# Split all eight pairs of the second interaction layer, stack the far products of two blocks, and fold the bias into the running sum

### What does this kernel compute?

```python
def _cin_layer(h, x0, W, b):
    bsz, H, d = h.shape
    M = x0.shape[1]
    z = jnp.einsum('bhd,bmd->bhmd', h, x0).reshape(bsz, H * M, d)
    out = jnp.einsum('bcd,oc->bod', z, W) + b[None, :, None]
    return jax.nn.relu(out)
out0 = _cin_layer(inputs, inputs, W0, b0)      # 32 x 32 products, 128 outputs
half = LAYER_SIZE[0] // 2
next_hidden = out0[:, :half, :]
direct0 = out0[:, half:, :]
direct1 = _cin_layer(next_hidden, inputs, W1, b1)   # 64 x 32 products, 128 outputs
result = jnp.sum(jnp.concatenate([direct0, direct1], axis=1), axis=-1)
...
h = jnp.concatenate([z, dense_ctx], axis=1)
h = jnp.maximum(h @ W_top1 + b_top1, 0.0)
h = jnp.maximum(h @ W_top2 + b_top2, 0.0)
y = h @ W_top3
```

### What does the change do?

Layer 1's eighth pair is split like the others, with its low part by GpSimd; VectorE makes three low parts a block where it made two, GpSimd five as before. The far products of two blocks are made together: 16 products of two features a block (their two weights are summed), two blocks in 32 rows, three copies of these rows, which give the high part, the low part, and the high part again for the low weights. GpSimd multiplies 96 rows and subtracts 32 rows every second block, ScalarE rounds between, new DMA loads bring the inputs, and TensorE takes one float32r matmul a block (98 rows) with weights that are zero for the other block; layer 0's bias is two rows of ones. The bias matmul of layer 1 goes: VectorE takes the maximum with minus the bias, and the sum starts at 16 times the bias. The turn of a later block's features stands ahead of the second layer-0 pair on TensorE, and on ScalarE its copy comes after pair 4's rounding. GpSimd's gathers run in another rhythm, eight of them ahead of the first block.

```diff
-    POOLED, BYDVE, PLAIN = "low by GpSimd", "low by VectorE", "plain"
+    STACK = 3 * Q + 2
+    FAR_LOADED = 16 * 6
+
+
+    POOLED, BYDVE = "low by GpSimd", "low by VectorE"
     PAIRS = [(0, 0, POOLED), (0, 2, BYDVE), (0, 4, POOLED), (0, 6, POOLED),
-             (1, 0, BYDVE), (1, 2, POOLED), (1, 4, POOLED), (1, 6, PLAIN)]
-    SPLIT = [i for i, p in enumerate(PAIRS) if p[2] != PLAIN]
+             (1, 0, BYDVE), (1, 2, POOLED), (1, 4, BYDVE), (1, 6, POOLED)]
+    SPLIT = list(range(len(PAIRS)))
     BY_POOL = [i for i, p in enumerate(PAIRS) if p[2] == POOLED]
     BY_DVE = [i for i, p in enumerate(PAIRS) if p[2] == BYDVE]
     NSP, NPOOL, NDVE = len(SPLIT), len(BY_POOL), len(BY_DVE)
-    PLAIN_K = [way * ZH + k for way, k, kind in PAIRS if kind == PLAIN][0]
...
+        far_x = sb("far_x", [STACK, 2, N])
+        far = sb("far", [3 * Q, N])
+        far_stack = sb("far_stack", [STACK, N], fp32r)
...
+            def load_far():
+
+                for r in range(3):
+                    for half in range(2):
+                        src = bass.AP(scratch, half * Q // 2 * N, [[2 * F * N, 2], [N, Q // 2], [1, N]])
+                        sp.dma_start(far_x[Q * r:Q * r + Q, half, :], src).then_inc(far_loaded, 16)
...
+                    if par == 0:
+
+                        wait(sp, x_stored, 32 * (t + 4))
+                        load_far()
...
+            def far_product(t):
+
+                wait(pool, far_loaded, FAR_LOADED // 2 * (t + 2))
+                wait(pool, far_split, t)
+                nc.gpsimd.tensor_tensor(far[:, :], far_x[0:3 * Q, 0, :], far_x[0:3 * Q, 1, :], op=ALU.mult).then_inc(far_made, 2)
+
+            def far_low(t):
+                wait(pool, far_rounded, t + 2)
+                nc.gpsimd.tensor_tensor(far_stack[0:Q, :], far[0:Q, :],
+                                        far_stack[0:Q, :].bitcast(fp32), op=ALU.subtract).then_inc(far_split, 2)
...
+            AHEAD = BPG - 4
+
+            def gathers_of(c):
+                first = (c - AHEAD) % BPG // 2 * 4
+                return range(first, first + 3) if c % 2 == 0 else range(first + 3, first + 4)
+
+            def group(g, par):
                 for c in range(BPG):
                     t = g * BPG + c
-                    if more and c == 0:
-                        wait(pool, ids_picked, g + 1)
+                    late = c >= AHEAD
+                    more = not (known(g) and g + (2 if late else 1) >= G)
+                    to = par if late else 1 - par
+                    todo = list(gathers_of(c)) if more else []
+                    if more and c == AHEAD:
+
+                        wait(pool, gathered, GATHERED * (g + 2))
+                        pick_ids(g + 2, par)
+                        wait(pool, ids_picked, g + 2)
+                    far_too = c % 2 == 1 and not (known(g) and t == T - 1)
+                    if far_too:
+                        far_product(t + 1)
                     for n, i in enumerate(BY_POOL):
                         low_part(t, i)
-                        if n in (0, 2, 3) and more and f < F:
-                            gather(f, 1 - par, ids_now[:, 1 - par, f:f + 1])
-                            f += 1
+                        if n == 0 and far_too:
+                            far_low(t + 1)
+                        if todo and (n in (0, 3) and c % 2 == 0 or n == 2):
+                            f = todo.pop(0)
+                            gather(f, to, ids_now[:, to, f:f + 1])
...
+            pick_ids(1, 1)
+            pool.wait_ge(ids_picked, 1)
+            for f in range(8):
+                gather(f, 1, ids_now[:, 1, f:f + 1])
+            far_product(0)
+            far_low(0)
...
+            def round_far(t):
+
+                wait(act, far_made, t + 2)
+                wait(act, out0_ready, t)
+                if known(t) and t == 0:
+                    act.wait_ge(ones_set, 1)
+                nc.scalar.activation(far_stack[0:3 * Q, :], far[:, :], ACT.Copy).then_inc(far_rounded, 2)
...
                 round_pair(t, 1)
+                if par == 1 and not (known(t) and t == T - 1):
+                    round_far(t + 1)
                 if not (known(t) and t >= T - 4):
                     stage_block(t + 4, par)
                 round_pair(t, 2)
                 round_pair(t, 3)
+                round_pair(t, 4)
                 if not (known(t) and t >= T - 3):
                     copy_x(t + 3, 1 - par)
-                round_pair(t, 4)
                 round_pair(t, 5)
                 if not (known(t) and t == T - 1):
                     relu0(t + 1)
                 round_pair(t, 6)
+                round_pair(t, 7)
...
-            def far_product(t, par):
-                wait_features(dve, part_of(Z0), t, par)
-                wait(dve, out0_ready, t - 1)
-                nc.vector.tensor_tensor(far[0:Q, par, :], base[0:Q, :], feat[0:Q, par, 1 + Z0, :], op=ALU.mult)\
-                    .then_inc(far_ready, 1)
...
-                nc.vector.scalar_tensor_tensor(a, out1[par][:, :], 0.0, a, op0=ALU.max, op1=ALU.add)\
+                nc.vector.scalar_tensor_tensor(a, out1[par][:, :], b1_minus[:, 0:1], a, op0=ALU.max, op1=ALU.add)\
...
+            nc.vector.tensor_scalar(acc1[:, :], acc1[:, :], b1_sum[:, 0:1], None, op0=ALU.add).then_inc(acc_biased, 1)
...
                     products0(t + 1, 1 - par, 1)
-                    far_product(t + 1, 1 - par)
                 low_part(t, 1)
                 product1(t, par, 3)
                 if not (known(t) and t == 0):
                     pool1(t - 1, 1 - par)
                 product1(t, par, 4)
                 product1(t, par, 5)
+                low_part(t, 4)
                 product1(t, par, 6)
-                low_part(t, 4)
+                product1(t, par, 7)
                 if more:
                     pool0(t + 1)
-                product1(t, par, 7)
+                low_part(t, 6)
...
-                wait(pe, far_ready, t + 1)
-                nc.tensor.matmul(out0[:, :], w0_far_sb[:, :], far[:, par, :], start=False, stop=True)\
+                wait(pe, far_split, t + 2 - par)
+                nc.tensor.matmul(out0[:, :], w0_stack[:, par, :], far_stack[:, :], start=False, stop=True)\
                     .then_inc(out0_ready, 1)
-
-            def bias1(t, par):
-                wait(pe, pooled1, t - 1)
-                nc.tensor.matmul(out1[par][:, :], b1_stack[:, :], ones[:, :], start=True, stop=False)
 
             def by_high(t, par, i):
                 j = SPLIT.index(i)
+                if i == 0:
+                    wait(pe, pooled1, t - 1)
...
-                bias1(t, par)
                 by_high(t, par, 0)
                 if more:
                     layer0(t + 1, 0)
                 by_low(t, par, 0)
                 by_high(t, par, 1)
+                if not (known(t) and t >= T - 3):
+                    turn_features(t + 3, 1 - par)
                 if more:
                     layer0(t + 1, 1)
                     layer0_far(t + 1, 1 - par)
-                if not (known(t) and t >= T - 3):
-                    turn_features(t + 3, 1 - par)
                 by_low(t, par, 1)
-                for i in (2, 3, 4, 5):
+                for i in (2, 3, 4, 5, 6, 7):
                     by_high(t, par, i)
-                    by_low(t, par, i)
-                plain(t, par)
-                by_high(t, par, 6)
-                by_low(t, par, 6, last=True)
+                    by_low(t, par, i, last=(i == 7))
...
+    for block in range(2):
+        for r in range(3):
+            rows = slice(F * r + F // 2 * block, F * r + F // 2 * (block + 1))
+            far[rows, 0, block, :] = w0[:, h, h + F // 2].T
+            far[rows, 1, block, :] = w0[:, h + F // 2, h].T
+        far[3 * F:3 * F + 2, 0, block, :] = x["L0_rec_b0"]
```

More of the change, by code:

```diff
@@ L4, with cin_tower_program @@
 from contextlib import ExitStack
-def cin_tower_program(nc, ids, ident, w0_fwd, w0_rev, w0_far, w1, w1_plain, b1, dense, wt1a, wt1b, bt1, wt2, bt2,
+def cin_tower_program(nc, ids, ident, w0_fwd, w0_rev, w0_far, w1, b1, dense, wt1a, wt1b, bt1, wt2, bt2,
                       wt3, tables, y):
@@ L62, in cin_tower_program @@
         w0_sb = sb("w0_sb", [P, Z0, P])
-        w0_far_sb = sb("w0_far_sb", [2 * Q, P])
-        w1_plain_sb = sb("w1_plain_sb", [P, 2, P])
+        w0_stack = sb("w0_stack", [STACK, 2, P], fp32r)
         w1_high = sb("w1_high", [P, NSP, 2, P], fp32r)
         w1_low = sb("w1_low", [P, NSP, 2, P], fp32r)
[L67 to L70, removed]
+        b1_sb = sb("b1_sb", [P, 1])
+        b1_minus = sb("b1_minus", [P, 1])
+        b1_sum = sb("b1_sum", [P, 1])
         bt1_sb = sb("bt1_sb", [P, J1])
@@ L78, in cin_tower_program @@
         prod0 = sb("prod0", [P, Z0 // 2, 2, N])
-        far = sb("far", [2 * Q, 2, N])
-        prod1 = sb("prod1", [P, 2, N])
+        far_x = sb("far_x", [STACK, 2, N])
+        far = sb("far", [3 * Q, N])
+        far_stack = sb("far_stack", [STACK, N], fp32r)
```

(97 more changed lines are left out.)

### What does the profiler show before the change?

One profiled execution on the slowest core, in us unless ns is written; L12 is line 12 of the kernel. 1 busy time (PEld: TensorE's weight loads), 2 busy tenths in 40 slices (PEclk: granted clock), 3 DMA queues, 4 the chain that ended last, 5 costly groups with the idle time before them and its releaser, 6 DMA issues.

```text
span 2273.3 us, 33826 instructions
## 1 busy us (share of the span) xinstructions
PE 2204.3 (97%) x7512; PEld 1362.7 (60%) x7512; DVE 2026.6 (89%) x1942; ACT 1455.7 (64%) x2081; POOL 1780.7 (78%) x911
## 2 busy tenths in 40 slices
PE   0899999999999999999999999999999999999999
PEld 0466666666666666666666666666666666666665
DVE  0799999999999999999999999999999999999997
ACT  0566666666666666666666666666666666666665
POOL 6588868887788877888778887888778887677673
PEclk9999999999999999999999999999999999999999
DMA  3656556566566565565566565566655665555660
GB/s 87 153 149 161 144 146 162 141 154 160 133 161 158 138 155 155 139 162 155 137 160 151 146 161 142 150 161 145 150 158 139 154 163 135 154 153 134 159 162 0
DMA packets 231372, 330.87 MB, mean 146 GB/s; under 512 B 45681, under 2 KB 78961, under 8 KB 231218
## 3 DMA queue, kind: packets, MB, share of 16 engines
q1 hardware_dynamic: 223154, 322.22, 55.2%
q0 software_dynamic: 8192, 8.40, 2.2%
HBM read 313.66 MB, written 16.78 MB: 145 GB/s over the span
## 4 chain that ended last, share of the span: by engine, by line
PE 96%; POOL 2%; issue 1%; DMA 0%; SPq 0%; ACT 0%; DVE 0%; ACTq 0%; POOLq 0%; DVEq 0%
PE out L584 20%; PE out L601 19%; PE out L610 19%; PE out L603 18%; PE out L617 10%; PE out L590 6%; PE out L595 2%; PE base L575 1%; POOL emb L284 1%; POOL low L280 0%; SPq L232 0%; DMA features_by_row<-turned_x 0%; PE full_ps L697 0%; ACT high L347 0%; PE out L677 0%
## 5 line engine op out<-in xcount | busy, mean ns | idle before, releaser
L280 POOL TENSOR_TENSOR low<-full,high 128x1024 fp32r<-128x1024 f32 x640 | 1524.3, 2392 | 409.0 <-ACT high L347 391.7
L347 ACT ACTIVATE high<-full 128x1024 fp32r<-128x1024 f32 x640 | 671.0, 1048 | 358.5 <-DVE full L464 358.1
L601 PE MATMUL out<-high,w_high 128*128 128x512 f32 x1792 | 773.4, 432 | 3.8 <-ACT high L347 3.8
L464 DVE TENSOR_TENSOR full<-hid,feat 128x1024 f32<-128x1024 f32 x640 | 762.9, 1206 | 0.4 <-ACT hid L353 0.4
L603 PE MATMUL out<-high,w_low 128*128 128x512 f32 x1792 | 708.0, 395 | 0.0
L610 PE MATMUL out<-low,w_high 128*128 128x512 f32 x1792 | 631.2, 433 | 1.3 <-POOL low L280 1.3
L584 PE MATMUL out<-prod,w_sb 128*128 128x512 f32 x1024 | 485.2, 597 | 15.2 <-DVE prod L443 15.2
L474 DVE TENSOR_TENSOR low<-full_ps,high 128x1024 fp32r<-128x1024 f32 x256 | 310.6, 1213 | 158.6 <-ACT high L347 158.6
L601 PEld LDWEIGHTS out<-high,w_high 128*128 128x128 f32 x1792 | 336.7, 188 | 134.7 <-ACT high L347 34.3
L610 PEld LDWEIGHTS out<-low,w_high 128*128 128x128 f32 x1792 | 329.4, 192 | 137.4 <-issue 62.5
L603 PEld LDWEIGHTS out<-high,w_low 128*128 128x128 f32 x1792 | 337.1, 188 | 100.8 <-issue 30.6
(11 more groups left out here) (77 smaller groups left out, 794.9 us busy)
## 6 DMA issues: line engine op xcount, KB each, us to landing
feat<-features_by_row SPq DMA_DIRECT2D x2304, 128.0 KB, 3.2
features_by_row<-turned_x SPq DMA_DIRECT2D x256, 64.0 KB
emb<-in_tbl_dram,ids_now POOLq DMA_INDIRECT x224, 3.7
full<-in_w_dram SPq DMA_DIRECT2D x1, 1024.0 KB, 7.3
emb<-in_tbl_dram,ids_sb POOLq DMA_INDIRECT x32, 2.5
emb<-in_wt_dram SPq DMA_DIRECT2D x1, 512.0 KB, 5.7
w_sb<-in_w_fwd_dram SPq DMA_DIRECT2D x1, 256.0 KB, 3.1
prod<-in_w_rev_dram SPq DMA_DIRECT2D x1, 256.0 KB, 3.0
```

Source lines behind the costliest of these rows:

```text
L280: nc.gpsimd.tensor_tensor(low[:, j, :, :], full[:, BY_POOL.index(i), :, :], high[:, j, :, :].bitcast(fp32), op=ALU.subtract).then_inc(low_ ...
L347: nc.scalar.activation(high[:, j, :, :], src, ACT.Copy).then_inc(high_ready, 1)
L464: nc.vector.tensor_tensor(full[:, n, :, :], hidden, partners, op=ALU.mult).then_inc(full_ready, 1)
L601: nc.tensor.matmul(out1[par][:, :], w1_high[:, j, half, :], high[:, j, half, :], start=False, stop=False)
```

### What were the times without the change?

| | |
|---|---|
| time, median of 3 runs | 2273.49 us (2272.05 to 2273.7) |
| the profiled execution: its time, its span | 2275.12 us, 2273.3 us |
| TensorE (PE) busy | 2204.3 us, 97% |
| VectorE (DVE) busy | 2026.6 us, 89% |
| GpSimd (POOL) busy | 1780.7 us, 78% |
| ScalarE (ACT) busy | 1455.7 us, 64% |
| granted TensorE clock | 0.998 of full speed |

### Faster or slower?

Run time went up by 30.2%.

The changed kernel takes 2958.79 us (median of 4 runs, 2955.86 to 2965.55), against 2273.18 us before: a ratio of 1.3021, 95% interval 1.2998 to 1.3044. It is 686 us slower; the forecast was 2190 us, faster than before.

The account below looks back on a forecast made before the run. TensorE bounded the old kernel at 16.9 us a block; VectorE would bound the new at 16.1, taken as 16.2 with handovers. 128 x 16.2 + 112 (head and tail) + 4 = 2190 us, 2145 to 2235 in 8 cases of 10.

Parts of the forecast that it names:

- 0.1 us for handovers: Per block: with three engines near 16 us some handovers cost, so 16.2 us is taken against VectorE's 16.1.
- The strongest way to be slower: GpSimd's far operations each cost a full low part, plus ScalarE's handover every second block: 17.4 us period, 2340 us; slower 0.05.
- VectorE becomes the bound at 16.1 us: Per block: VectorE's 15.6 us loses the far product (0.67), gains a low part (1.21), and becomes the bound.
- Most of VectorE's wait for ScalarE goes: Most of 158.6 us goes: with the transpose ahead of float32 matmuls, its copy no longer holds up the rounding.
- TensorE needs 15.4 us and GpSimd 15.1: Per block: TensorE falls from 16.9 to 15.4 us; GpSimd's low parts, gathers and 2.4 us of far operations make 15.1.
- TensorE's savings: Per block on TensorE: plain pair split saves 0.36 us, one-pass far product 0.83, dropped bias matmul 0.36.
- The head gets 4 us longer, by eight gathers: Ahead of the first block: eight gathers, partly hidden, add 4 us to the head.

### Why was the prediction wrong?

The main cause of the measured outcome, 2958.79 us for 2273.18 before where 2190 was forecast: the loads that feed the stacked far products have the two blocks as their outermost dimension, and so went through two of the 16 DMA engines (in the trace a mean busy share of the 16 of 0.13 to 0.14, where two are 0.125, and 48 GB/s). They landed 12 us behind their last issue. GpSimd's far product stands ahead of its low parts and waited for them, 13 us in every second block, and TensorE waited 788 us in all for the low parts behind it. With only the order of these loads' dimensions turned, the same bytes landed in 2.2 us and the kernel took 2336.05 us instead of 2958.79 us: 623 of the 686 us lost.

The steps of the prediction:

- **What was in the sum.** The forecast of 2190 us added up the operations of each engine (TensorE 15.4, VectorE 16.1, GpSimd 15.1 us a block) and 0.1 us for handovers. The far inputs' new way through memory had no term at all, and no reason was given for leaving it out: copy, store to memory, wait for the store, six loads, and only then GpSimd. This is the step that failed. In the changed kernel GpSimd starts its product 15.6 us after the first of these loads is issued. Without the far loads in the loop, all else in place, the kernel took 2243.85 us: 715 us lie in this one missing term, the lower clock behind the waits included.
- **The strongest way to be slower** was GpSimd's two far operations at the price of full low parts, with a handover through ScalarE, 2340 us. It was the wrong one: the operations took 1257 and 1269 ns, 2.53 us together for the forecast's 2.4, and with the handover in place and the loads in time a kernel with one VectorE subtraction less had a block in 15.46 us, far below that way's 17.4.
- **A second, smaller cost of the same way.** It also started too late. With the 16 rows as the outermost dimension of the loads, GpSimd still waited 3.4 us in the mean (4.1 at most) in every second block. With the store of the turned features also issued ahead of four feature loads, the first far load was issued 2.1 us earlier behind ScalarE's copy, and the time fell from 2336.05 to 2237.52 us.
- **VectorE becomes the bound at 16.1 us: right in kind, low in size.** With the loads in time it was busy for 395.4 of 400 us and a block took 16.5 us, 0.3 above the forecast's 16.2 and only 0.4 below the 16.96 us of before (983.9 us for 58 blocks). Its own work was 16.3 us a block (98.9% of 16.5) for the forecast's 16.1: the operation that takes the maximum and adds it took 740 ns where it was 669 before, and each multiplication and subtraction 2 to 9 ns more. The 0.3 us make some 40 us of the kernel without far loads in the loop; the other 13 of its 54 us above 2190 lie in the head and the tail (2243.85 less 128 x 16.52 is 129, for 112 + 4). With one of the three subtractions left out of the kernel of 2237.52 us, the time fell by 137 us, to 2100.38 us.
- **Most of VectorE's wait for ScalarE goes: right, once the loads were in time.** It was 158.6 us before, 683 us in the changed kernel, and 1.0 us without far loads in the loop. That the place of the transpose did this was not tested alone.
- **TensorE needs 15.4 us and GpSimd 15.1: right.** That same run of 2100.38 us has a block in 15.46 us, with TensorE busy for 98.7% of it and GpSimd for 97.6%, which is 15.1 us. So TensorE's savings (0.83 us for the far product, 0.36 us for the bias matmul, 0.36 us for the plain pair) were priced well in sum; no run has each alone.
- **The head gets 4 us longer, by eight gathers: mis-sized, and for another reason.** ScalarE's first copy of the base row came at 60.7 us before and at 82.8 us in the changed kernel, 22 us later. The eight gathers were done at 62.9 us. In the start, too, the work stood still for the far loads, for which ScalarE's third copy waited 35.1 us (13.0 before, for the store) and GpSimd 19.5 us. With the loads' rows outermost the copy of the base row came at 77.0 us: 16 us remain in the head.
- **The clock** follows from the wait and adds to it. While TensorE waits, the granted clock falls from 1.0 to 0.5, from 2.4 to 1.2 GHz, and the first matmuls behind it start 0.43 us apart; later they start 0.23 us apart. Over the whole kernel the granted clock was 0.855, with the rows outermost 0.949, with the store first too 0.992. No run separates what the clock adds from the wait itself.

The stretches of the changed kernel that show the clock (stretch, busy us of TensorE, its weight loads, VectorE, ScalarE and GpSimd, then the granted clock, the DMA share and GB/s):

```profile
1533.00:1534.00 1.00, 0.89 (x3) 0.06 (x1) 1.00 (x2) 0.00 (x0) 0.00 (x0) 1.00 0.99 240
1534.00:1536.00 2.00, 0.00 (x0) 0.00 (x0) 2.00 (x4) 0.00 (x0) 0.00 (x0) 1.00 1.08 214
1536.00:1538.00 2.00, 0.00 (x0) 0.00 (x0) 2.00 (x2) 0.00 (x0) 0.00 (x0) 0.56 1.06 205
1538.00:1540.00 2.00, 0.00 (x0) 0.00 (x0) 0.19 (x1) 0.00 (x0) 0.00 (x0) 0.50 1.08 222
```

They also show one thing that was not separated. The far loads' 384 KB at the 48 GB/s they had alone are 8.2 us (an estimate), and their first bytes moved 2.0 us behind the first issue, but it was 15.6 us from the first issue to GpSimd's start. From 1533 us on the feature loads behind them kept all 16 engines busy at some 210 GB/s, 13 GB/s each, half of what one of the two moved before. That this sharing makes the rest is likely by these numbers; no run tested it.

### What carries over to other kernels?

A change that gives an engine's work to another by way of memory adds a chain of its own: write down its length (copy, store, wait, issue, landing) beside the engine that waits at its end, before adding up busy times. Price a new load by the shape of its transfer and not by its bytes: look at what its outermost dimension is on both sides. Here 16 rows in the place of two blocks were worth 623 us. And where an engine works in a fixed order, an operation whose input may come late holds back everything behind it, however small it is.

### What did the runs show of the hardware?

- The same six transfers of 64 KB moved at 47 to 49 GB/s, with a share of 0.13 to 0.14 of the 16 DMA engines, with the two blocks outermost. With the 16 rows outermost they moved at 105 GB/s and a share of 0.40 in a microsecond in which they were alone, and landed 2.2 us behind their issue (median).
- GpSimd's two-input operation took its time from the elements in a row and not from the number of rows, in three groups: a product of 96 x 512 in 1257 ns, subtractions of 32 x 512 in 1269 ns and of 128 x 1024 in 2393 ns. So three stacked copies of the far rows should cost it no more than one, which no run tried.
- Three engines can be kept above 97% busy at once: TensorE 394.9, VectorE 393.7 and GpSimd 390.4 of 400 us in the run with one VectorE subtraction left out.
